# Eight-layer attention and expert program: stores of the sorted expert layers nine tiles behind the loads, and layer-end work on other tiles

### Which function is being tuned?

```python
# L1 ffn ("moe1"); xf: 2048 tokens x 128
routing = softmax(xf @ router_w.T); top_w, top_i = top_k(routing, 2)
top_w = top_w / sum(top_w); combine[n, top_i] += top_w
h = silu(xf @ w_gate[e].T) * (xf @ w_up[e].T)          # 256 wide
out = sum_e combine[:, e] * (h @ w_down[e].T)
# L2 ffn ("moe2")
z = layernorm(x); probs = softmax(z @ rW + rb); w = top 2 of probs, renormalised
hid = gelu(z @ W1[e] + b1[e]); out = x + sum_e w[:, e] * (hid @ W2[e] + b2[e])
```

### Which lines change?

SyncE goes through the layer with each store nine tiles behind the load of the same step instead of six. The number of load buffers (six) and of output buffers (four) is as it was, and so are the semaphores that loads and stores wait for. Joins, the sums (`stats`), the norm and the transposes of the next attention beside the last tiles are put to tiles up to two later; GpSimd makes the reciprocal root one token tile (two fetches) earlier.

```diff
 AHEAD = 6
+STORED_AFTER = 9
 KEPT = 4
-EARLY_TILES = (33, 34, 36, 37, 39, 41, 43, 45)
-JOIN_TILES = {"moe1": (30, 32, 33, 34, 36, 38, 40, 42), "moe2": (29, 31, 33, 35, 37, 39, 41, 43)}
+EARLY_TILES = (33, 35, 36, 37, 39, 41, 43, 45)
+JOIN_TILES = {"moe1": (30, 32, 33, 35, 37, 39, 41, 43), "moe2": (30, 32, 34, 36, 39, 41, 43, 45)}
-LAST_TILES = {"stats": 36, "norm": 39, "turn": 40}
+LAST_TILES = {"stats": 37, "norm": 40, "turn": 41}
             def pass_tiles(s):
-                for j in range(ALL_TILES + AHEAD):
+                for j in range(ALL_TILES + STORED_AFTER):
                     if j < ALL_TILES:
                         load_tile(s, j)
-                    if j >= AHEAD:
-                        store_output(s, j - AHEAD)
-                    if s == "moe1" and j - AHEAD == SLOTS_TILE:
+                    if j >= STORED_AFTER:
+                        store_output(s, j - STORED_AFTER)
+                    if s == "moe1" and j - STORED_AFTER == SLOTS_TILE:
                         spread_heads(*EARLY)
@@ sorted_tiles, GpSimd
-                    if s == "moe1" and t == 5:
+                    if s == "moe1" and t == 4:
                         make_rstd(EARLY[0], 0, False)
-                    if s == "moe2" and t == 6:
+                    if s == "moe2" and t == 5:
                         pool.wait_ge(loaded["att3"], 16)
                         make_rstd_all("att3", 0, GROUPS["att3"][0])
```

### What did one profiled run look like?

One profiled execution on the slowest core, in us unless ns is written; L12 is line 12 of the kernel. 1 busy time (PEld: TensorE's weight loads), 2 busy tenths in 40 slices (PEclk: granted clock), 3 DMA queues, 4 the chain that ended last, 5 costly groups with the idle time before them and its releaser, 6 DMA issues.

```text
span 796.4 us, 15312 instructions
## 1 busy us (share of the span) xinstructions
PE 643.5 (81%) x4712; PEld 470.0 (59%) x4712; DVE 490.2 (62%) x1428; ACT 387.5 (49%) x860; POOL 303.5 (38%) x456
## 2 busy tenths in 40 slices
PE   2687888799998887899776887747988778599997
PEld 1355665466665545799754554426877556366655
DVE  4678665877778732656667785635756664554453
ACT  5355564466666555456424554525776454232221
POOL 4435454433323045343637654282544740100000
PEclk9999998999999988799986997876999999799999
DMA  6264323233333101134343542012443300124331
GB/s 179 63 158 104 99 70 106 84 104 90 90 98 99 28 28 47 54 116 116 87 111 111 138 108 67 12 40 61 147 131 95 114 14 1 63 58 108 98 97 58
DMA packets 93575, 68.71 MB, mean 86 GB/s; under 512 B 9800, under 2 KB 84424, under 8 KB 93272
## 3 DMA queue, kind: packets, MB, share of 16 engines
q1 hardware_dynamic: 89400, 59.34, 27.0%
q0 software_dynamic: 4096, 8.40, 3.5%
HBM read 30.94 MB, written 14.35 MB: 57 GB/s over the span
## 4 chain that ended last, share of the span: by engine, by line
PE 29%; DVE 9%; issue 7%; DMA 6%; POOL 5%; ACT 3%; SPq 1%; DVEq 0%; ACTq 0%; POOLq 0%
PE ps L2395 4%; PE ps L2433 4%; PE ps L2435 4%; PE ps L2446 4%; PE ps L2405 3%; DMA ht<-gathered 2%; DMA late<-outputs_moe,placed 2%; DVE negmax L974 2%; POOL late L1617 2%; PE ps L2034 1%; POOL gathered L1599 1%; PE ps L2094 1%; PE ps L2082 1%; PE ps L2389 1%; PE ps L2110 1%
## 5 line engine op out<-in xcount | busy, mean ns | idle before, releaser
L974 DVE TENSOR_REDUCE negmax<-ps 128x2 f32<-128x512 f32 x256 | 169.7, 685 | 88.7 <-PE ps L2082 87.9
L1742 ACT ACTIVATE exps<-ps 128x512 f32<-128x512 f32 x256 | 148.5, 598 | 104.4 <-PE ps L2094 103.5
L2082 PE MATMUL ps<-stack 96*128 96x256 bf16 x512 | 103.1, 296 | 25.8 <-DVE negmax L974 22.4
L2094 PE MATMUL ps<-stack 99*128 99x256 bf16 x512 | 101.1, 288 | 20.5 <-DMA stack<-maxt 18.6
L1599 POOL DMA_INDIRECT gathered<-z,placed x64 | 62.4, 976 | 66.2 <-PE ps L2389 29.4
L1617 POOL DMA_INDIRECT late<-outputs_moe,placed x64 | 62.2, 972 | 54.4 <-DMA outputs_moe<-y_kept 28.2
L2094 PEld LDWEIGHTS ps<-stack 99*128 99x128 bf16 x512 | 44.0, 101 | 62.4 <-DMA stack<-maxt 25.9
L2082 PEld LDWEIGHTS ps<-stack 96*128 96x128 bf16 x512 | 48.5, 104 | 50.5 <-DVE negmax L974 37.8
L2110 PE MATMUL ps<-exps,values 128*32 128x256 f32 x1024 | 73.6, 405 | 1.2 <-ACT exps L1742 1.0
L2405 PE MATMUL ps<-pack_moe,ht 128*128 x368 | 60.5, 288 | 1.3 <-DVE y_kept L1381 0.6
L1983 ACT ACTIVATE gated<-ps 128x512 f32<-128x512 f32 x36 | 21.5, 597 | 80.3 <-PE ps L2435 80.3
(11 more groups left out here) (225 smaller groups left out, 1274.8 us busy)
## 6 DMA issues: line engine op xcount, KB each, us to landing
stack<-qk_parts SPq DMA_DIRECT2D x168, 128.0 KB
stack<-weights_t SPq DMA_DIRECT2D x32, 256.0 KB, 3.3
outputs_moe<-y_kept SPq DMA_DIRECT2D x92, 64.0 KB
ht<-gathered SPq DMA_DIRECT2D x44, 128.0 KB, 2.2
pack_moe<-in_moe SPq DMA_DIRECT2D x11, 256.5 KB, 3.9
pack_moe<-in_moe SPq DMA_DIRECT2D x6, 429.5 KB, 4.2
gathered<-y_kept SPq DMA_DIRECT2D x10, 256.0 KB, 3.7
pack_moe<-in_moe SPq DMA_DIRECT2D x1, 1732.0 KB, 8.0
```

Source lines behind the costliest of these rows:

```text
L974: dve.tensor_reduce(negmax_of[b % 2][:, :, h:h + 1].rearrange("p t h -> p (t h)"), ps[:, h % 2, :].rearrange("p (t k) -> p t k", t=2), AX, ...
L1742: nc.scalar.activation(exps[:, i, :], ps[:, 2 + h % 2, :], ACT.Exp, scale=scale)\
L2082: last = pe.matmul(ps[:, h % 2, t * T:(t + 1) * T], st[0:MAXROW, h, 0, t * P:(t + 1) * P], st[0:MAXROW, h, 1, :], start=True, stop=True)
L2094: last = pe.matmul(ps[:, 2 + h % 2, t * T:(t + 1) * T], st[0:MAXROW + 3, h, 1, t * P:(t + 1) * P], st[0:MAXROW + 3, h, 0, :], start=True, ...
```

### How fast was the old version?

| | kernel before |
|---|---|
| median of three executions | 800.1 us |
| profiled execution, own time | 798.22 us |
| its span in the profile | 796.4 us |
| mean granted TensorE clock | 0.927 |
| TensorE matmuls busy | 643.5 us (81%) |
| VectorE busy | 490.2 us (62%) |
| ScalarE busy | 387.5 us (49%) |
| GpSimd busy | 303.5 us (38%) |

### What happened to the run time?

Change in run time: -1.3%.

| | before | after |
|---|---|---|
| median of the executions compared | 798.1 us (4) | 787.83 us (4) |
| ratio after / before | | 0.9867, 95% interval 0.9825 to 0.9908 |
| profiled execution, own time | 798.22 us | 787.0 us |
| its span | 796.4 us | 785.2 us |
| mean granted TensorE clock | 0.927 | 0.926 |

The account below looks back on a forecast made before the run. Tiles run back to back on TensorE except for load waits. Load waits of 15.3 us plus the 3.7 us root wait made 19 us at most; about 11 us kept gave 789 us, 8 chances in 10 for 780 to 798 us.

Parts of the forecast that it names:

- The main term of the sum: Both sorted layers, moe1 and moe2: tile loads held behind late stores in SyncE's order should nearly stop waiting, 15.3 us at most.
- the wait for the root: In moe1, VectorE's 3.7 us wait for GpSimd's root, holding up the tiles, should mostly go.
- Loads behind stores: Three load waits in moe1 (10.2 us) and two in moe2 (5.1 us) should nearly vanish with stores nine behind.
- The third of these loads: In moe1, the last of three tile loads on the chain of waits, 4.18 us, counted within the 10.2 us.
- That this wait should mostly go: In moe1, most of VectorE's 3.7 us wait for the root should go, since GpSimd makes it two fetches earlier.
- Stores hardly move.: SyncE's stores: the load now ahead waits for a transpose in about the output's step, so four output buffers should suffice.
- its way to a slower end: Later joins lengthen VectorE's tail; stores behind a blocked load hold back buffers and fetches: 4 or 5 us a layer, 809 us.
- Keeping a bit over half, 11 us: Of 19 us at most, about 11 us reaches the end, giving 789 us.
- GpSimd's sends: GpSimd's sends to and fetches from DRAM take their own time and become the next limit in both layers; no separate size.
- later joins: Joins come one or two tiles later, a reason why not all of the 19 us reaches the end; no separate size.

### Why was the prediction right in its number and wrong in its reason?

Predicted were 789 us, within 780 to 798; measured were 787.83 us, 1.3% less than before. The time and the direction held. The main term of the sum did not, so the number is in good part luck.

The main cause is the wait for the root. In the first sorted layer VectorE put the norm of the next attention between two tiles and stood 3.67 us for a reciprocal root that GpSimd made only after twelve fetches; TensorE stood 3.74 us with it. The change makes the root two fetches earlier and puts the norm and the joins beside it one tile later. With these two parts alone, SyncE's stores still six tiles behind, the kernel took 0.9913 of the time before (0.9881 to 0.9945), and tiles 37 to 45 of the layer went from 21.17 us to 14.61 us, as with the whole change (14.60). That is about two thirds of the gain. With the new order of SyncE alone the ratio was 0.9994 (0.9966 to 1.0022): its first layer was 4.3 us shorter than before, its second 2.5 us longer.

Point by point:

- Loads behind stores, 15.3 us at most (10.2 us in the first sorted layer, 5.1 us in the second). This step failed. The term was the sum of the lengths of five load transfers on the chain of waits. Such a piece is as long as the transfer, not as long as TensorE is late. For the load that the chain gave 3.65 us, tile 12 was transposed 2.32 us after tile 11, in a layer where a tile takes 1.45 us: it cost 0.87 us. The one of 2.33 us cost 0.54 us (tile 8 came 1.99 us after tile 7), the one of 4.18 us cost 1.28 us: 2.7 us for the three, not 10.2. Tiles 2 to 37 of the first layer, where the first two lay, went from 54.62 to 52.21 us; they took 52.9 to 54.6 us in three traces with stores six behind and 52.1 to 53.1 us in four with nine, 1.3 us less in the mean.
- The third of these loads, 4.18 us, stood near the end, straight behind a store in SyncE's order, in the stretch that the wait for the root had upset. Either part of the change takes it away: tile 44 came 3.18 us after tile 43 before, and 1.90 us after it both with the new order alone, where the wait for the root stood, and with the earlier root and later tiles alone. So the account of a load behind a late store was right here; its price was not.
- The wait for the root, 3.7 us. Right as a mechanism, too small. Tiles 37 to 45 fell by 6.57 us: 5.8 us of it between tiles 37 and 40, where the wait stood, the rest with the load of tile 44. More hung on the wait than its own length: the eight matmuls behind the gap took 1.89 us instead of 1.06, the granted clock of the 3 us from 386 us on was 0.62, between the two levels of 1.2 and 2.4 GHz, and 0.89 in the 5 us after, where the kernel after the change has 1.00. The Trainium skill, page "TensorE: Matmul & The Clock Gate", section "What's actually happening", has the array idle at 1.2 GHz and at 2.4 GHz when busy; the trace agrees, with a gap of 3.74 us followed by a clock of 0.62. A root of the same kind at the end of the second layer, which the prediction did not count, where VectorE had stood 1.35 us, gave 3.00 us more (tiles 42 to 45, 7.13 to 4.13 us); moving the root alone brought this stretch to 4.29 us.
- That this wait should mostly go, since the root is made two fetches earlier. The earlier root alone gave 0.9941 (0.9903 to 0.9979) and left 1.24 us of the wait, with tiles 37 to 45 in 18.08 us; only with the later tiles beside it was nothing left. The later tiles alone gave 0.994 (0.9904 to 0.9976); what they did to the wait is open, as the one trace of that kernel is of its slowest execution.
- "Stores hardly move." This failed in the second layer. The load of its 24th tile, tile 23, the first of the second half, waits until GpSimd has sent all rows of that half. It now stands ahead of three more stores in SyncE's order, and for 7.4 us none went out; the four output buffers filled and VectorE waited 4.7 us. The price is smaller than this looks. Tiles 22 to 26 went from 5.01 to 9.94 us, but most of that is the wait for the sends: in every trace tile 23 came 4.4 to 5.5 us after the last send began, however early tile 22 was. That send began 25.46 us after tile 2, where it was 23.56 us before the change; no run says whether the order did this. With the second layer's stores six behind again and all else changed, tile 23 came 29.67 us after tile 2 instead of 29.95, tiles 23 to 26 took 3.72 us instead of 4.87, all the layer's tiles 59.85 us instead of 60.53, and the kernel 0.9844 of the time before (0.9791 to 0.9898). With the sends let go earlier, tile 23 came 26.92 us after tile 2, tiles 23 to 26 took 3.84 us, VectorE's wait was 0.9 us and the layer's tiles took 55.85 us. The prediction had this as its way to a slower end, and priced it at 4 to 5 us a layer; it came in one layer of the two, at about 1 us against the same kernel with that layer's stores six behind. The Trainium skill, page "DMA: Bandwidth & Descriptors", section "Anatomy of one DMA — SWDGE (gpsimd) path", says that DMA engines do not wait on semaphores and that the wait is on the issuing sequencer, before dispatch. The trace agrees: behind a load that could not go yet no store was issued for 7.4 us, and at the end four outputs lay ready.
- Keeping a bit over half, 11 us. The discount was right by its size alone. It was argued by GpSimd's sends, which did become the limit of the second layer's first half, as the prediction said, and by later joins, of which no run shows a cost. The 11 us that came were not the ones that had been counted.

What stays open: how much the order adds to the rest. With lists and root alone the ratio was 0.9913, with the order in both layers 0.9867, with the order in the first layer alone 0.9844, and the intervals overlap. Compared directly, all four executions with the order in the first layer (782.79 to 784.57 us) lie below all nine without it (787.54 to 793.81 us), 6.6 us between the medians. The traces place 1.2 to 1.3 us of this in the first layer's tiles (68.03 to 66.81 or 66.69 us), and most of the rest in parts of the program that are the same in both kernels. So beside the other parts the order in the first layer is worth something between 1.2 and 6.6 us, and no run says what. In the second layer the traces give it a loss of 0.9 us (59.67 to 60.53 us).

### What carries over to other kernels?

Price a wait by how late the engine that sets the pace is, from one tile to the next, and not by the length of the piece in the chain of waits: a transfer of 3.65 us on the chain cost 0.87 us, while a wait of 3.67 us on an engine that every tile needs cost 5.8 us over three tiles, since TensorE came out of it with a slow clock. Work slipped in between tiles for a later stage must have its inputs well ahead; that was worth 0.9% here, and moving work by one tile and a root by two fetches did it. Where loads and stores share one engine's program order, more distance between them frees the loads but puts more stores behind any load that has to wait for something else: look for that load first. And a stretch that grows by as much as the one ahead of it shrinks is one wait that has moved, not a new cost.

### What did the runs show that was not expected?

The part of the program ahead of the first sorted layer, the same in all kernels, took from 320.84 to 327.85 us in eight traces, and the part behind the second from 186.84 to 191.41 us. Each of these is as large as most effects looked at here, and stretches of 5 to 60 us between two tiles, such as 14.60, 14.61, 14.61 and 14.74 us in four kernels, told causes apart that total times could not.
